# Second cross attention with three banks for its half maxima and its denominators once per batch; inverse roots in fewer operations

## The chip, the cores and the metric

The kernel is one program on one core of one Trainium2 chip. A core has five engines that run their own instruction streams and meet at semaphores: TensorE (PE, with its weight loads shown apart as PEld), VectorE (DVE), ScalarE (ACT), GpSimd (POOL) and SyncE (SP, which here issues every DMA). On-chip data lies in SBUF; matmuls write to PSUM, which has eight banks of 512 fp32 columns on 128 partitions. The metric is the device time of one execution in microseconds.

## The reference

```python
x = x + L0_xattn(layernorm(x), ctx)   # self attention, MLP, first cross attention (1500 keys), MLP
x = x + L0_ffn(layernorm(x))          # 8 experts, top 2, gate and up by SiLU
x = x + L1_xattn(layernorm(x), ctx)   # second cross attention, below
x = x + L1_ffn(layernorm(x))          # causal self attention, 8 experts, top 2, ReLU

def L1_xattn(q, kv, Wq, Wk, Wv, Wo, bo):
    qh, kh, vh = heads(q @ Wq), heads(kv @ Wk), heads(kv @ Wv)      # 16 heads of 64
    attn = softmax(einsum('bhnd,bhmd->bhnm', qh, kh) * 64 ** -0.5)
    out = einsum('bhnm,bhmd->bhnd', attn, vh)
    return out.transpose(0, 2, 1, 3).reshape(B, N, 1024) @ Wo + bo

def layernorm(x, eps=1e-5):
    m, v = mean(x), var(x)
    return (x - m) / sqrt(v + eps)
```

There are 8 batches of 56 tokens with 128 channels, and a context of 1500 keys with 64 channels per batch. All data is fp32. The norms also stand inside the four parts, with their own scales and shifts.

## The kernel before

Every engine's stream is written out by hand, so what runs ahead of what on an engine is the order of the code; between engines only semaphores count. The two cross attentions share their code (`cross(call)`, call 0 and 1).

One batch of a cross attention has 16 x 56 = 896 columns of queries (heads times tokens), in two halves of 448 (h2 = 0, 1), and 1500 keys in 12 tiles of 125. A pair of key tiles is one step. A step n = 6b + i of TensorE computes the scores of step n + 1, the half maxima of the next batch, and then the weighted values of step n. I write i0 to i5 for the step in its batch. A unit is a step's half h2; unit u holds the scores of two key tiles, in PSUM banks 2 h2 and 2 h2 + 1, as three matmul terms (low and high parts: Ql Kh, Qh Kl, Qh Kh; line 1860). In call 1 the row maximum has to be added too. For the units of i0 and i1 that is a fourth term (mrow); for the units of i2 to i5 ("seeded") ScalarE has written the row maxima into the bank before (`seed`, line 962) and three terms add to them.

- ScalarE's order: two exponentials (line 942, PSUM to P, one per unit), then the seeds of the next step, so that scores can't start before both the exponential has read the bank and the seed has been written. Between them it moves the output (line 950), the denominators (line 956) and, in call 1, rounds the keys of the batch after next (line 929).
- The half maxima: TensorE computes scores of queries against half of the 12 key tiles at a time (t = 0, 1, line 1828) into one bank, and VectorE reduces that bank (line 1284). A batch has 11 such pairs. Three of them come ahead (`LEAD`), the rest in the steps. Call 0 walks over three banks with the table `MAX_BANKS`, where bank 7 is left free in steps in which key transposes use it; call 1 has banks 4 and 5 alone, one for each t.
- The row maximum is transposed by TensorE at the start of i4 (line 1838), copied by VectorE to negT (line 1298), and sent by SyncE to mrow and, over DRAM, to the seed row.
- The denominators of call 1: GpSimd adds P of two steps into one sum (lines 709 and 713: three adds for a pair of steps), in two buffers in turn, and TensorE multiplies that sum by ones into bank 7 (line 1893) at the end of each odd step, three times per batch. ScalarE moves bank 7 (line 956), SyncE spreads it, VectorE inverts it (line 1307), SyncE spreads the inverses, and VectorE divides the batch's output (line 1311) in i5 of the next batch.
- `rsqrt` on VectorE: a guess from the exponent bits and three Newton steps of three operations, each of which waits for the one before (`seq`). It stands in twelve norms over tokens (tiles of 112 x 4 numbers) and two times over the context's keys.
- `to_fm` on TensorE transposes a normalised tile for the next product. Before it come filler matmuls (`keep_warm`, line 1572).
- `zero_pads(0)` on GpSimd: sets vals (128 x 4096) and the pads of Pm to zero at the start.

## Time and profile before

| | |
|---|---|
| time, median of 3 runs | 761.07 us (760.76 to 767.77) |
| profiled execution | 765.74 us, of which the span is 763.8 us |
| busy: PE, DVE, ACT, POOL | 687.0, 480.9, 417.4, 322.4 us |
| second cross attention, full batch | steps of some 4 us, six to a batch |
| DMA | 34.65 MB, mean 45 GB/s |

The span is what the profile's clock covers, from the first instruction to the last; the rest of the execution lies around it. Times in rows are microseconds from the start of the span.

### The profile page before, as it was taken

What the parts mean: (1) busy time and instruction counts of PE and PEld (TensorE: products, weight loads), DVE (VectorE), ACT (ScalarE), POOL (GpSimd) and SP (SyncE); (2) the same over time, 40 slices, a digit from 0 to 9 for tenths busy, and PEclk for the clock granted to TensorE, in tenths of its full rate; (3) what the DMA queues carried; (4) which work ended last, traced back from release to release, by engine and by line L of the source; (5) the groups of instructions that cost most, each with busy time, mean ns of one, the idle gap of its engine ahead of it and who ended that gap; (6) DMA issues with size and microseconds to landing.
All of it is one profiled execution on the core that took longest, in us unless ns stands there. A gap on an engine that the chain in (4) does not pass through costs nothing.

```text
span 763.8 us, 11892 instructions
## 1 busy us (share of the span) xinstructions
PE 687.0 (90%) x4388; PEld 424.7 (56%) x4388; DVE 480.9 (63%) x1124; ACT 417.4 (55%) x640; POOL 322.4 (42%) x224
## 2 busy tenths in 40 slices
PE   1878789999999999879999999999999998878894
PEld 0555445555555554558995565555555543535794
DVE  7887986566676622578772855665766502556775
ACT  1632383555555554136653887678667784322781
POOL 4221470221022000203643878888788884001372
PEclk9987867999999999989999999999999999997898
DMA  9600200000000001304331011211121001000520
GB/s 242 130 1 2 66 1 1 1 14 14 14 13 2 14 16 44 105 3 146 129 69 42 1 44 46 57 33 37 47 57 37 15 26 68 0 1 14 166 85 12
DMA packets 26091, 34.65 MB, mean 45 GB/s; under 512 B 9218, under 2 KB 15922, under 8 KB 26034
## 3 DMA queue, kind: packets, MB, share of 16 engines
q1 hardware_dynamic: 26034, 33.90, 15.4%
q8 instruction: 35, 0.57, 0.3%
q14 instruction: 22, 0.18, 0.1%
HBM read 33.39 MB, written 0.34 MB: 44 GB/s over the span
## 4 chain that ended last, share of the span: by engine, by line
PE 72%; DVE 20%; issue 3%; ACT 3%; POOL 1%; DMA 1%; SPq 0%; DVEq 0%; ACTq 0%
PE PS L1881 19%; PE PS L1860 16%; PE PS L1828 9%; PE PS L2025 6%; PE PS L2038 5%; DVE mx L1284 3%; PE PS L1598 2%; PE PS L1612 2%; DVE outs L1311 2%; PE PS L1590 1%; PE PS L1668 1%; PE PS L1893 1%; DVE hat L1128 1%; PE PS L1789 1%; PE PS L1572 1%
## 5 line engine op out<-in xcount | busy, mean ns | idle before, releaser
L1284 DVE TENSOR_REDUCE mx<-PS 128x1 f32<-128x500 f32 (+2 forms) x352 | 210.9, 647 | 102.8 <-PE PS L1828 102.1
L942 ACT ACTIVATE P<-PS 125x896 f32<-125x896 f32 x192 | 168.2, 917 | 118.4 <-PE PS L1860 117.0
L1828 PE MATMUL PS<-Kh,Qh 64*128 64x500 f32 (+1 forms) x448 | 130.6, 386 | 4.7 <-DVE mx L1284 2.0
L713 POOL TENSOR_TENSOR sums<-sums,P 125x896 f32<-125x896 f32 x48 | 101.3, 2111 | 32.9 <-ACT P L942 31.0
L1828 PEld LDWEIGHTS PS<-Kh,Qh 64*128 64x128 f32 x448 | 71.3, 195 | 73.3 <-issue 33.2
L1860 PE MATMUL PS<-Ql,Kh 64*125 64x448 f32 x384 | 99.1, 405 | 0.5 <-ACT PS L962 0.5
L1860 PE MATMUL PS<-Qh,Kh 64*125 64x448 f32 x384 | 88.8, 371 | 0.0
L743 POOL TENSOR_TENSOR wl<-we,wh 128x1024 fp32r<-128x1024 f32 (+1 forms) x16 | 30.2, 1891 | 137.0 <-DVE wh L1381 137.0
L692 POOL TENSOR_TENSOR Kl<-Y,Kh 128x750 fp32r<-128x750 f32 x16 | 29.1, 1825 | 129.1 <-ACT Y L921 113.2
L1881 PE MATMUL PS<-P,craw 125*64 125x448 f32 x384 | 82.8, 552 | 0.0
L1881 PE MATMUL PS<-P,XX 125*64 125x448 f32 x384 | 82.7, 552 | 0.0
L1860 PE MATMUL PS<-Qh,Kl 64*125 64x448 f32 x384 | 79.7, 373 | 0.4 <-DMA Qh<-negT 0.4
L2025 PE MATMUL PS<-xhl,wh 128*128 128x448 f32 x192 | 61.6, 389 | 2.7 <-ACT sg L1052 1.4
L962 ACT ACTIVATE PS<-li2x 125x896 f32<-125x896 f32 x64 | 56.2, 918 | 0.0
L1860 PEld LDWEIGHTS PS<-Ql,Kh 64*125 64x125 f32 x384 | 47.9, 186 | 14.8 <-ACT PS L962 4.2
L709 POOL TENSOR_TENSOR sums<-P 125x896 f32<-125x896 f32 x24 | 51.6, 2149 | 4.0 <-ACT P L942 4.0
L1860 PEld LDWEIGHTS PS<-Qh,Kh 64*125 64x125 f32 x384 | 50.9, 187 | 2.0
L1860 PEld LDWEIGHTS PS<-Qh,Kl 64*125 64x125 f32 x384 | 45.2, 188 | 2.7 <-DMA Qh<-negT 1.1
L1881 PEld LDWEIGHTS PS<-P,craw 125*64 125x64 f32 x384 | 23.3, 136 | 37.1 <-issue 32.9
L1881 PEld LDWEIGHTS PS<-P,XX 125*64 125x64 f32 x384 | 23.5, 136 | 36.2 <-issue 34.3
L2025 PEld LDWEIGHTS PS<-xhl,wh 128*128 128x128 f32 x192 | 38.7, 201 | 7.6 <-ACT sg L1052 1.7
L1394 DVE TENSOR_TENSOR al<-PS,ah 128x448 fp32r<-128x448 f32 x64 | 38.1, 617 | 1.7
(243 smaller groups left out, 1084.2 us busy)
## 6 DMA issues: line engine op xcount, KB each, us to landing
we<-in_W SPq DMA_DIRECT2D x16, 256.0 KB, 3.0
li2x<-maxima SPq DMA_DIRECT2D x8, 437.5 KB
rden<-inverses SPq DMA_DIRECT2D x28, 112.0 KB, 2.8
Y<-in_ctxT SPq DMA_DIRECT2D x8, 375.0 KB, 6.0
we<-in_gp SPq DMA_DIRECT2D x8, 256.0 KB, 2.6
we<-in_up SPq DMA_DIRECT2D x8, 256.0 KB, 2.9
we<-in_dp SPq DMA_DIRECT2D x8, 256.0 KB, 3.9
craw<-in_ctx SPq DMA_DIRECT2D x1, 2016.0 KB
```

What stands on the lines that cost most here:

```text
L709: pool.tensor_tensor(sums[:, m % 2], P[:, 0, :, 0, :], P[:, 0, :, 1, :], ALU.add).then_inc(pair_added, 1)
L713: pool.tensor_tensor(sums[:, m % 2], sums[:, m % 2], P[:, 1, :, t, :], ALU.add).then_inc(pair_added, 1)
L743: pool.tensor_tensor(wl[:, e % 2, 0:first], we[:, e % 2, 0:first], wh[:, e % 2, 0:first].bitcast(f32), ALU.subtract).then_inc(up_split, 1)
L942: sc.activation(P[:, n % 2, h2, :, :], PS[0:KP, 2 * h2:2 * h2 + 2, 0:HALF], ACT.Exp, scale=scale) \
L962: sc.activation(PS[0:KP, 2 * h2:2 * h2 + 2, 0:HALF], seed_row[:, h2 * HALF:(h2 + 1) * HALF].unsqueeze(1).broadcast_to([KP, 2, HALF]), ACT. ...
L1284: v.tensor_reduce(dst, src, AX.X, ALU.max).then_inc(max_read[t], 1)
L1394: v.tensor_tensor(al[:, e % 2, c, :], PS[:, up_bank(call, c), 0:TOK], ah[:, e % 2, c, :].bitcast(f32), ALU.subtract).then_inc(lo_done, 1)
L1828: ins = pe.matmul(PS[:, max_bank(call, b, m, t), k * n:(k + 1) * n], q[:, r * 128:(r + 1) * 128], Kh[64 * t:64 * t + 64, b % 3, o:o + n], ...
L1860: ins = pe.matmul(PS[0:KP, 2 * h2 + t, 0:HALF], lhs[0][64 * t:64 * t + 64, lhs[1], i * KP:(i + 1) * KP] if lhs else one_rows[64 * t:64 * t ...
L1881: ins = pe.matmul(PS[64 * h2:64 * h2 + 64, 6, 0:HALF], values, P[:, i % 2, h2, t, :], start=i == 0 and t == 0, stop=i == KPAIRS - 1 and t ...
L2025: mm = pe.matmul(PS[:, bank, 0:TOK], w[:, e % 2, j, c * 128:(c + 1) * 128], x, start=i == 0, stop=i == 2)
L2038: mm = pe.matmul(PS[:, 4 + e % 2, 0:TOK], w[:, e % 2, c * 128:(c + 1) * 128], x[:, e % 2, c, :], start=i == 0 and c == 0, stop=i == 2 and ...
```

## The change

Four things change. The half maxima of call 1 use the same three-bank table as call 0, bank 7 among them. The denominators of a batch are computed in one go, three groups of four matmuls at the end of i1 of the next batch (of the last batch: as before, in i3, i5 and after the end), from five sums instead of two; for the three more, parts of wA, of xn and yn (now one tensor xy) and of the context's statistics (now one tensor ctx_stats) serve, which are free by then. `rsqrt` has a first step of third order and one Newton step: eight operations instead of ten (nine with the addition of eps ahead of it). vals is zeroed by ScalarE instead of GpSimd.

```diff
+def denominators_at(n):
+    b, i = divmod(n, KPAIRS)
+    if b == BATCH - 1 and i in (3, 5):
+        return [n // 2 - 1]
+    return [KPAIRS // 2 * (b - 1) + j for j in range(KPAIRS // 2)] if b and i == 1 else []
...
-    k = m - LEAD if call == 0 else 0
-    return MAX_BANKS[k // 2 % KPAIRS][k % 2][t] if call == 0 else 4 + t
+    k = m - LEAD
+    return MAX_BANKS[k // 2 % KPAIRS][k % 2][t]
...
+        all_sums = [sums[:, 0], sums[:, 1], halves(wA[0:KP, 0:HQ]), xy[0:KP, :, :], halves(ctx_stats[:, 0:HQ])]
...
             def zero_pads(call):
-                if call == 0:
-                    seq(pool.memset(vals[:, 0:4096], 0.0))
-                else:
+                if call == 1:
...
-                    if m >= 2:
-                        pool.wait_ge(den_ps, m - 1)
-                    pool.tensor_tensor(sums[:, m % 2], P[:, 0, :, 0, :], P[:, 0, :, 1, :], ALU.add).then_inc(pair_added, 1)
+                    if m >= len(all_sums):
+                        pool.wait_ge(den_ps, m - len(all_sums) + 1)
+                    pool.tensor_tensor(all_sums[m % len(all_sums)], P[:, 0, :, 0, :], P[:, 0, :, 1, :], ALU.add).then_inc(pair_added, 1)
...
             load_table(0, ACT.Exp)
+            sc.activation(vals[:, 0:4096], ones[:, 0:1].broadcast_to([128, 4096]), ACT.Identity, scale=0.0) \
+                .then_inc(values_zeroed, 1)
...
-                for _ in range(3):
-                    seq(v.tensor_tensor(tmp, y, y, ALU.mult))
-                    seq(v.scalar_tensor_tensor(tmp, tmp, -0.5, var, ALU.mult, ALU.mult))
-                    seq(v.scalar_tensor_tensor(y, tmp, 1.5, y, ALU.add, ALU.mult))
+                seq(v.tensor_tensor(tmp, y, y, ALU.mult))
+                seq(v.scalar_tensor_tensor(tmp, tmp, 3.0 / 8.0, var, ALU.mult, ALU.mult))
+                seq(v.scalar_tensor_tensor(tmp, tmp, 1.25, tmp, ALU.subtract, ALU.mult))
+                seq(v.scalar_tensor_tensor(y, tmp, 45.0 / 64.0, y, ALU.add, ALU.mult))
+                seq(v.tensor_tensor(tmp, y, y, ALU.mult))
+                seq(v.scalar_tensor_tensor(tmp, tmp, -256.0 / 27.0, var, ALU.mult, ALU.mult))
+                seq(v.scalar_tensor_tensor(y, tmp, 4.0, y, ALU.add, ALU.mult))
...
-                    if call == 0 and (b or m >= 2):
+                    if b or m >= 2:
                         b_, m_, t_ = max_before(b, m, t)
-                        pe.wait_ge(max_read[t_], CHUNKS * b_ + m_ + 1)
-                        if max_bank(call, b, m, t) == 7 and (b >= 2 or m >= LEAD):
+                        pe.wait_ge(max_read[t_], CHUNKS * (b_ + BATCH * call) + m_ + 1)
+                        if max_bank(b, m, t) == 7 and (b >= 2 or m >= LEAD):
                             at, i = divmod((UNITS * (b - 1) + m - LEAD) // 2, KPAIRS)
-                            pe.wait_ge(y_ready, min(2 * at + (4 if i < 2 else 5 if i < 4 else 6), 2 * BATCH))
+                            if call == 0:
+                                pe.wait_ge(y_ready, min(2 * at + (4 if i < 2 else 5 if i < 4 else 6), 2 * BATCH))
+                            elif at > (i < 2):
+                                pe.wait_ge(d_moved, at - (i < 2))
...
                     if i == 0 and b:
                         pe.wait_ge(d_moved, b)
+                    if i == 0 and b < BATCH - 2:
+                        b_, m_ = half_slots(UNITS * (b + 1) + 2)
+                        pe.wait_ge(max_read[1], CHUNKS * (b_ + BATCH) + m_ + 1)
...
-                    if call == 1 and n >= 3 and n % 2:
-                        denominators(n // 2 - 1)
+                    for m in denominators_at(n) if call == 1 else []:
+                        denominators(m)
```

On TensorE, at the end of i1 of batch 1 in call 1, before the change (a name in brackets is a semaphore that the row waits for; in the changed kernel line 1828 is 1844, 1860 is 1876, 1881 is 1897 and 1893 is 1912):

```order
L1860 MATMUL PS<-Qh,Kl 125x448 x2
L1828 MATMUL PS<-Kh,Qh 128x500 [waits max_read_0]
L1860 MATMUL PS<-Qh,Kh 125x448 x2
L1828 MATMUL PS<-Kh,Qh 128x500 [waits max_read_1]
L1893 MATMUL PS<-sums,ones 32x224 [waits pair_added]
L1893 MATMUL PS<-sums,ones 32x224 x3
L1881 MATMUL PS<-P,craw 64x448 [waits p_ready]
```

The same place after the change:

```order
L1876 MATMUL PS<-Qh,Kl 125x448 x2
L1844 MATMUL PS<-Kh,Qh 128x500 [waits max_read_1]
L1876 MATMUL PS<-Qh,Kh 125x448 x2
L1844 MATMUL PS<-Kh,Qh 128x500 [waits max_read_0]
L1912 MATMUL PS<-sums,ones 32x224 [waits max_read_1,pair_added]
L1912 MATMUL PS<-sums,ones 32x224 x3
L1912 MATMUL PS<-sums,ones 32x224 [waits pair_added]
L1912 MATMUL PS<-sums,ones 32x224 x3
L1912 MATMUL PS<-wA,ones 32x224 [waits pair_added]
L1912 MATMUL PS<-wA,ones 32x224 x3
L1897 MATMUL PS<-P,craw 64x448 [waits p_ready]
```

One group of four matmuls has become three, the first of which waits for a read of bank 7 too; the halves now wait for the reader of the bank that they take over, which can be that of the other t.

On TensorE, at the end of i3 of the same batch, before the change:

```order
L1860 MATMUL PS<-Qh,Kh 125x448 x2
L1828 MATMUL PS<-Kh,Qh 128x250 [waits max_read_1]
L1893 MATMUL PS<-sums,ones 32x224 [waits d_moved,pair_added]
L1893 MATMUL PS<-sums,ones 32x224 x3
L1881 MATMUL PS<-P,craw 64x448 [waits p_ready]
```

After the change:

```order
L1844 MATMUL PS<-Kh,Qh 128x250 [waits max_read_1]
L1876 MATMUL PS<-Qh,Kh 125x448 x2
L1844 MATMUL PS<-Kh,Qh 128x250 [waits d_moved,max_read_0]
L1897 MATMUL PS<-P,craw 64x448 [waits p_ready]
L1897 MATMUL PS<-P,craw 64x448 x3
L1854 MATMUL PS<-ident,negm 7x128 [waits negm_ready]
```

The group is gone from i3, and its wait for d_moved now stands ahead of the half maxima that use bank 7.

On GpSimd, at the start of the kernel, before the change:

```order
L646 MEMSET XX 125x36 [waits consts_step]
L651 MEMSET vals 128x4096 [waits consts_step]
L656 MEMSET Pm 128x32x8 [waits consts_step]
L663 TENSOR_TENSOR Pm<-S,mask_later 120x16x56 [waits exp_done] x2
L663 TENSOR_TENSOR Pm<-S,mask_later 120x16x56 [waits pt_ps,exp_done] x2
```

After the change:

```order
L656 MEMSET sel 1x64 [waits consts_step]
L657 MEMSET XX 125x36 [waits consts_step]
L665 MEMSET Pm 128x32x8 [waits consts_step]
L672 TENSOR_TENSOR Pm<-S,mask_later 120x16x56 [waits exp_done] x2
L672 TENSOR_TENSOR Pm<-S,mask_later 120x16x56 [waits pt_ps,exp_done] x2
```

The memset of vals is gone from GpSimd, and that of Pm follows the constants at once; ScalarE does the zeroing behind its first table load.

## Rows read from the trace of the kernel before

**Rows 1.** The page's chain that ended last, shares by engine and by line.

```profile
PE 72%; DVE 20%; issue 3%; ACT 3%; POOL 1%; DMA 1%; SPq 0%; DVEq 0%; ACTq 0%
PE PS L1881 19%; PE PS L1860 16%; PE PS L1828 9%; PE PS L2025 6%; PE PS L2038 5%; DVE mx L1284 3%; PE PS L1598 2%; PE PS L1612 2%; DVE outs L1311 2%; PE PS L1590 1%; PE PS L1668 1%; PE PS L1893 1%; DVE hat L1128 1%; PE PS L1789 1%; PE PS L1572 1%
```

**Rows 2.** Timeline, TensorE, second cross attention: start, duration, instruction, idle before it.

```profile
507.68 0.28 PE L1838 MATMUL PS<-ident,negm 128*7 128x128 f32 x1
...
513.66 0.59 PE L1893 MATMUL PS<-sums,ones 125*32 125x224 f32 x8
514.18 1.72 PE L1881 MATMUL PS<-P,craw 125*64 125x448 f32 x8
...
516.64 0.49 PE L1828 MATMUL PS<-Kh,Qh 64*128 64x500 f32 x1
...
520.36 0.49 PE L1828 MATMUL PS<-Kh,Qh 64*128 64x500 f32 x1
...
524.79 0.38 PE L1828 MATMUL PS<-Kh,Qh 64*128 64x250 f32 x1
...
528.73 0.38 PE L1828 MATMUL PS<-Kh,Qh 64*128 64x250 f32 x1
...
533.05 0.28 PE L1838 MATMUL PS<-ident,negm 128*7 128x128 f32 x1
...
533.97 0.36 PE L1860 MATMUL PS<-Ql,Kh 64*125 64x448 f32 x2
```

**Rows 3.** Timeline, TensorE, first cross attention, starts of i1, i2, i3, i4.

```profile
194.72 0.49 PE L1828 MATMUL PS<-Kh,Qh 64*128 64x500 f32 x1
...
198.25 0.65 PE L1768 MATMUL PS<-ident,XX 125*128 125x125 f32 x4
...
202.85 0.35 PE L1828 MATMUL PS<-Kh,Qh 64*128 64x250 f32 x1
...
206.28 0.43 PE L1768 MATMUL PS<-ident,XX 125*128 125x125 f32 x2
```

**Rows 4.** Timeline, second cross attention, GpSimd and VectorE around the division.

```profile
510.63 4.31 POOL L713 TENSOR_TENSOR sums<-sums,P 125x896 f32<-125x896 f32 x2 [1.83 <-ACT P L942]
...
512.88 2.53 DVE L1311 TENSOR_TENSOR outs<-ostage,rden 128x448 f32<-128x448 f32 x1
...
514.89 1.90 POOL L692 TENSOR_TENSOR Kl<-Y,Kh 128x750 fp32r<-128x750 f32 x1
...
515.34 2.51 DVE L1284 TENSOR_REDUCE mx<-PS 128x1 f32<-128x500 f32 x4
```

**Rows 5.** Timeline, ScalarE, second cross attention, steps i3 and i4.

```profile
530.01 1.71 ACT L942 ACTIVATE P<-PS 125x896 f32<-125x896 f32 x2
531.61 1.77 ACT L962 ACTIVATE PS<-li2x 125x896 f32<-125x896 f32 x2
```

**Rows 6.** One batch's stretch: length, busy PE, PEld, DVE, ACT, POOL, clock, DMA.

```profile
508.00:533.50 25.50, 25.34 (x183) 13.40 (x185) 16.39 (x27) 18.63 (x23) 20.95 (x11) 1.00 0.16 44
```

**Rows 7.** Timeline, start of the kernel: GpSimd's memset, VectorE's second norm, ScalarE.

```profile
8.50 3.55 POOL L651 MEMSET vals<- 128x4096 f32 x1
...
11.40 0.67 DVE L1138 TENSOR_SCALAR rs<-mv 112x4 f32<-112x4 f32 x1
...
12.11 0.33 DVE L1108 TENSOR_SCALAR rs<-rs 112x4 int32<-112x4 int32 x1
...
15.97 0.72 ACT L789 ACTIVATE xn<-PS,cols 128x448 f32<-128x448 f32 x1 [13.67 <-PE PS L1580]
```

**Rows 8.** Timeline, VectorE, the norm in the first MLP.

```profile
63.67 0.17 DVE L1138 TENSOR_SCALAR rs<-mv 112x4 f32<-112x4 f32 x1
...
65.85 1.11 DVE L1128 TENSOR_SCALAR hat<-tb,mv,rs 112x128 f32<-112x128 f32 x4
```

**Rows 9.** Timeline, TensorE, transposes behind filler matmuls in two places.

```profile
310.77 1.08 PE L1580 MATMUL PS<-ident,hat 112*128 112x112 f32 x4 [0.55 <-DVE hat L1128]
...
409.84 0.94 PE L1580 MATMUL PS<-ident,hat 112*128 112x112 f32 x4
```

More of the change, by code:

```diff
@@ L53, in seeds_up_to, with max_bank @@
     return u // UNITS * (UNITS - SEEDED_FROM) + u % UNITS - SEEDED_FROM + 1
-def max_bank(call, b, m, t):
+def max_bank(b, m, t):
     if b == 0:
@@ L69, in max_before @@
     order = order[:order.index((b, m, t))]
-    return [o for o in order if max_bank(0, *o) == max_bank(0, b, m, t)][-1]
+    return [o for o in order if max_bank(*o) == max_bank(b, m, t)][-1]
+def denominators_at(n):
[3 more added lines that the diff above has]
+    return [KPAIRS // 2 * (b - 1) + j for j in range(KPAIRS // 2)] if b and i == 1 else []
 def heads_of_tile(r):
@@ L145, in build_program @@
         rs = sb("rs", [TP, 6, TILES])
-        xn = sb("xn", [128, TOK])
-        yn = sb("yn", [128, TOK])
+        xy = sb("xy", [128, 2, TOK])
+        xn, yn = xy[:, 0, :], xy[:, 1, :]
         wA = sb("wA", [128, 6 * 512])
@@ L173, in build_program @@
         craw = sb("craw", [KP, BATCH * KT, CTX])
[L174 to L177 removed]
+        ctx_stats = sb("ctx_stats", [KP, 10 * BATCH * KT])
+        cmean, crstd = ctx_stats[:, 0:BATCH * KT], ctx_stats[:, BATCH * KT:2 * BATCH * KT]
+        cst = ctx_stats[:, 2 * BATCH * KT:8 * BATCH * KT].rearrange("p (k s) -> p k s", s=6)
+        ctmp = ctx_stats[:, 8 * BATCH * KT:].rearrange("p (a k) -> p a k", a=2)
         mx = sb("mx", [128, HQ_TILES, 4])
@@ L256, in build_program @@
         w_a1 = [wA[:, 1536:2048], wA[:, 2048:2560], wA[:, 2560:3072]]
+        halves = lambda x: x.rearrange("p (h q) -> p h q", h=2)
+        all_sums = [sums[:, 0], sums[:, 1], halves(wA[0:KP, 0:HQ]), xy[0:KP, :, :], halves(ctx_stats[:, 0:HQ])]
         seed_row = li2x[0:KP, 0:HQ]
@@ L712, in add_pair @@
                         pool.wait_ge(pair_added, 3 * m + 1 + t)
-                        pool.tensor_tensor(sums[:, m % 2], sums[:, m % 2], P[:, 1, :, t, :], ALU.add).then_inc(pair_added, 1)
+                        pool.tensor_tensor(all_sums[m % len(all_sums)], all_sums[m % len(all_sums)], P[:, 1, :, t, :], ALU.add).then_inc(pair_added, 1)
             def cross(call):
@@ L1275, in maximum @@
                         v.wait_ge(max_ps[t], g * CHUNKS + m + 1)
-                        bank = max_bank(call, b, m, t)
+                        bank = max_bank(b, m, t)
                         if m < HQ_TILES:
@@ L1815, in max_scores @@
                         pe.wait_ge(qh_ready, HEADS * call + heads_of_tile(m))
-                    if call == 0 and (b or m >= 2):
+                    if b or m >= 2:
                         b_, m_, t_ = max_before(b, m, t)
-                        pe.wait_ge(max_read[t_], CHUNKS * b_ + m_ + 1)
-                        if max_bank(call, b, m, t) == 7 and (b >= 2 or m >= LEAD):
+                        pe.wait_ge(max_read[t_], CHUNKS * (b_ + BATCH * call) + m_ + 1)
+                        if max_bank(b, m, t) == 7 and (b >= 2 or m >= LEAD):
                             at, i = divmod((UNITS * (b - 1) + m - LEAD) // 2, KPAIRS)
-                            pe.wait_ge(y_ready, min(2 * at + (4 if i < 2 else 5 if i < 4 else 6), 2 * BATCH))
-                    elif b == 0 and m >= 2 or b == 1 and m < LEAD:
-                        pe.wait_ge(max_read[t], CHUNKS * g + m - 1)
+                            if call == 0:
+                                pe.wait_ge(y_ready, min(2 * at + (4 if i < 2 else 5 if i < 4 else 6), 2 * BATCH))
+                            elif at > (i < 2):
+                                pe.wait_ge(d_moved, at - (i < 2))
                     elif g:
-                        pe.wait_ge(max_read[t], CHUNKS * g + (m if b else 0))
+                        pe.wait_ge(max_read[t], CHUNKS * g)
                     q = Qh[64 * t:64 * t + 64, b, :, :].rearrange("p h q -> p (h q)")
                     for k, r in enumerate(tiles):
-                        ins = pe.matmul(PS[:, max_bank(call, b, m, t), k * n:(k + 1) * n], q[:, r * 128:(r + 1) * 128],
+                        ins = pe.matmul(PS[:, max_bank(b, m, t), k * n:(k + 1) * n], q[:, r * 128:(r + 1) * 128],
                                         Kh[64 * t:64 * t + 64, b % 3, o:o + n], start=True, stop=True)
@@ L1893, in denominators @@
                         ins = pe.matmul(PS[32 * j:32 * j + 32, 7, 0:QUARTER], ones64[:, 0:32],
-                                        sums[:, n % 2, h2, o:o + QUARTER], start=i == 0, stop=i == KPAIRS // 2 - 1)
+                                        all_sums[n % len(all_sums)][:, h2, o:o + QUARTER], start=i == 0, stop=i == KPAIRS // 2 - 1)
                     ins.then_inc(den_ps, 1)
```

7 lines of the change are left out of this document (2 added, 5 removed).

## Prediction

> **What bounds the kernel now.** I read the chain that ended last first [rows 1]: TensorE holds 72% of it and VectorE 20%, and the lines at its head are those of the two cross attentions: 1881 (weighting of values), 1860 (scores), 1828 (scores for maxima). So an edit pays only where TensorE waits or works longer than it must, or where VectorE's small serial operations stand between two TensorE stretches. Next I read TensorE's own timeline over one batch of the second cross attention [rows 2]. The batch is six steps, which I call i0 to i5 by the step's number in its batch; the row maximum's transpose opens i4. It lasts 533.05 - 507.68 = 25.37 us. Then I read the same steps of the first cross attention, which already has the three-bank table [rows 3], the VectorE and GpSimd rows around the division [rows 4], ScalarE's rows [rows 5], and for the small operations the start of the kernel [rows 7] and one norm [rows 8].
>
> **The norms' roots.** The old root is ten operations, the new one eight. One row to the next: eleven operations between the two rows of [rows 8] take 65.85 - 63.67 = 2.18 us, 0.198 each, since each waits for the one before it. Two fewer give 0.39 us per norm. Twelve norms over tokens stand in the program, and two over the context. Which of them end on the path? In to_fm, TensorE runs filler matmuls and then waits for VectorE's tiles. Where the transpose row has an idle time whose releaser is hat, the norm is late and its gain counts; the smallest such slack is 0.55 us [rows 9], more than 0.39. In the norm ahead of the second cross attention the transposes at 409.84 follow the filler with no idle time [rows 9]: there nothing is gained. The same holds for the two norms and two context roots ahead of the first cross attention, where the filler before the transposes at 90.81 covers them (it too follows without idle time). That leaves nine: two at the start, one in the first MLP, one in the second, two in the experts' part, one after the second cross attention, one after the last self attention, one at the end. 9 x 0.39 = **3.5 us**. The Trainium skill (VectorE: DVE Perf Modes, on the TRN2 errata) gives (N + 151) / 0.96 ns for an fp32 tensor_tensor, which is 0.16 us for four elements; by it alone nine norms would give 2.9 us. I keep the row's spacing, which includes the wait.
>
> **The zeroing of vals.** GpSimd's memset takes 3.55 us from 8.50 and VectorE's tensor_scalar issued at 11.40 takes 0.67 us, to the memset's end; the one at 12.11, beside the memset of Pm, takes 0.33 [rows 7]. The same two forms take 0.17 [rows 8]. Both are in the second norm, on the path. With the big memset on ScalarE and the small one over by then, 0.50 + 0.16 = **0.7 us**. ScalarE's 4096 columns are not in the trace. The nearest row is an 896-column activation of 0.9 us [rows 5]; at four and a half times its columns this is about 4 us. It starts at about 2.3 us, and ScalarE has nothing before the first move at 15.97, after 13.67 us idle [rows 7]: cost nothing. Uncovered it would be 4 us. GpSimd's next work is far later, so nothing is gained there.
>
> **Three banks for the half maxima.** This should make the second cross attention's steps like the first's. In i1 the first takes 198.25 - 194.72 = 3.53 us [rows 3], the second 524.79 - 520.36 = 4.43 with one group of denominators, whose length is 514.18 - 513.66 = 0.52 [rows 2]: without it 3.91, so 0.38 is lost to waits for a bank. In i3 the first takes 3.43 and the second 4.32 - 0.52 = 3.80: 0.37 lost. i2 has banks 4 and 5 in both tables: nothing.
> In i5 and i0 it is the division of the former batch. It waits in VectorE's queue until GpSimd's add ends at 510.63 + 4.31 = 514.94 and ends at 515.41 [rows 4]; only then come the reduces from 515.34, and TensorE's second half maximum of i0 starts at 516.64 [rows 2], after the second of them. In the new table that half needs bank 5, which is the first of those reduces, over near 515.97. So it starts, and i0 ends, 0.64 us earlier. Free of waits it would start 0.3 us after i0 does, and i0, with the denominators gone from i5, near 514.18 + 1.65 (the weighting, issue to issue) - 0.52 = 515.31, so at 515.6: **0.4 us of stall stays**. The Trainium skill (SBUF — State Buffer, Who interferes with whom) says that a VectorE instruction with two SBUF inputs is shut out for the whole of a GpSimd instruction that reads SBUF. By it the division stays blocked as now; if it slipped ahead, the 0.4 us would go too.
>
> **Denominators.** Three groups move to i1: +1.04 us there, -0.52 in i3 and in i5. The work is the same. Their first waits: GpSimd's last add of the batch ended at 514.94 and i1's end is over 7 us later, so pair_added costs nothing. The added wait on max_read asks for the bank-7 half of i1. By the first cross attention's pace TensorE reaches the denominators 1.88 us into i1, and two reduces of 0.63 behind a 0.4 us matmul are over at 1.7: nothing, by a margin of 0.2. Behind it on TensorE stand the weighting and all later scores. The wait for d_moved in i3 has all of i2 as cover (3.94 us). On GpSimd the five sums drop a wait that did not bind. It is busy 20.95 of 25.5 us [rows 6], below 24.8.
>
> **What is late next: ScalarE's seeds.** From i1 to i4 ScalarE alternates two exponentials and two seed copies without a gap, and TensorE needs both seeds. The seeds from 531.61 end at 533.38 [rows 5], 8.59 us after i2 begins at 524.79. TensorE's second unit of i4 wants the second 0.92 us into i4. Now that is 533.97, after it; with i3 shorter by 0.89 it is 533.08. So i4 stalls **about 0.33 us**.
> Per full batch: i1 -0.38 + 1.04, i3 -0.37 - 0.52, i4 +0.33, i5 and i0 -0.64, sum **-0.54**: 24.83 us. Five such batches (1 to 5) give -2.7. Batch 0 has no denominators left and no division: -0.38 - 0.89 - 0.52 + 0.33 = -1.46. Batch 6 has no halves in i4 to i0: +0.66 - 0.89 + 0.33 - 0.52 = -0.42. The last batch takes three groups instead of one in i1, +1.04, and can't win it back: it has no half maxima, so ScalarE's pair of exponentials and pair of seeds, 1.71 + 1.77 us [rows 5], is longer than TensorE's own work in a step, and each later pair of exponentials starts as much later as i2 does. Together -2.7 - 1.46 - 0.42 + 1.04 = **-3.5 us**.
>
> **Sum.** -3.5 - 0.7 - 3.5 = -7.7 us on the profiled execution of 765.74 us (span 763.8). The median of the runs is 761.07, and all the pieces are fixed durations, so 761.07 - 7.7 = **753.4 us**, 1.0% faster.
>
> **Rivals.** (a) The stalls that I leave in don't come: the division falls ahead of GpSimd's add, or the seeds keep up. For it: the two adds of the row at 510.63 take 2.15 each, so the second began near 512.78, 0.1 us ahead of the division [rows 4], and a small shift flips that. Against it: the divisions of the batches before and after have rows like that one, 2.5 us each, so the order is stable. It gives 0.73 more in five batches and 0.33 in two: -12 us, 749 us. (b) The steps end with ScalarE or SyncE and the cross attention gives nothing: a pair of exponentials and a pair of seeds is 3.5 us of ScalarE, so i2, i3 and i4 can't go below it plus a hand-over, and SyncE issues the loads of inverses ahead of mrow, which lands later against i5 when i4 starts sooner. Then only the small operations count: 756.9 us. (c) Slower: the division, now elsewhere against GpSimd's row of adds, is caught behind one operation more. GpSimd goes from its last add straight to the low keys, 1.9 us [rows 4]. Each of six batches would then hold TensorE 1.9 us longer in i0: -7.7 + 11.4 = +3.7, 764.8 us. It decides once the division is issued after 514.94 by today's times, 2 us later than now; nothing that I see moves it so far. (d) The change does less than it says: the filler matmuls take the norms' gain. The slacks of [rows 9] say no; if it were half, 755.2 us, inside the range.
>
> **How the numbers follow.** About 1% is what a measurement of this kernel can tell from no change; the bound here is 753.5 us. Forecast 0.50, (a) 0.22, (b) with (d) 0.22, (c) 0.06. The forecast sits on the bound, so somewhat more than half of it counts as faster, with all of (a): faster 0.50. (c) ends 0.5% slower, inside 1% unless it holds a batch twice: slower 0.03, within 1% 0.47. The range takes (a) and (b) with a microsecond or two of the small unknowns around them, and leaves (c) out: 748 to 759 us.
>
> **What the new profile would show.** Right: the second tensor_scalar norm row near 10 us at 0.17; two fewer small rows per norm; a batch of about 24.8 us between row-maximum transposes; three groups of denominators in a row in i1, about 1.5 us; i3 near 3.4; a hold of about 0.3 us on seeds in i4; divisions still at 2.5 us. What would make it wrong: VectorE as a releaser ahead of the denominators, ScalarE's seeds holding i2 or i3 too, mrow's load as releaser in i5, or divisions of 0.6 us.

## The result and the profile after

The changed kernel takes 755.66 us (median of four runs, 753.06 to 756.28) against 764.42 us for the kernel before on the same chip: a ratio of 0.9893, interval 0.9858 to 0.9927. The forecast was 753.4 us. The medians of the kernel before differ from chip to chip and call to call (761.07, 764.42, 764.65, 763.17, 762.91), more than many of the edits are worth. Two slow executions, one of e7_keys at 759.35 us and one of e4_filler_before at 1251.32 us, count in the medians below but not in the ratios or the table by clock; why the second took so long is open. The profiled executions are 765.74 us before and 755.63 us after, their spans 763.8 and 753.9 us: **-9.9 us where -7.7 was forecast**.

The page's chain of the changed kernel, by engine and by line; it answers to [rows 1]:

```profile
PE 72%; DVE 16%; ACT 6%; issue 3%; POOL 2%; DMA 1%; SPq 0%; DVEq 0%; ACTq 0%; POOLq 0%
PE PS L1897 18%; PE PS L1876 15%; PE PS L1844 9%; PE PS L2044 7%; PE PS L2057 5%; DVE mx L1299 3%; PE PS L1613 3%; PE PS L1605 3%; PE PS L1587 2%; ACT PS L971 1%; PE PS L1912 1%; PE PS L1683 1%; PE PS L1804 1%; ACT P L951 1%; PE PS L1783 1%
```

VectorE's share falls from 20 to 16%, and ScalarE's seeds (line 971) are new among the lines.

The same batch of the second cross attention as in [rows 2], TensorE's timeline (start, duration, instruction, idle before it). Starts of i4, i5, i0, i1, i2, i3 and again i4:

```profile
503.12 0.28 PE L1854 MATMUL PS<-ident,negm 128*7 128x128 f32 x1
503.58 0.47 PE L1876 MATMUL PS<-Ql,Kh 64*125 64x448 f32 x2 [0.18 <-ACT PS L971]
...
507.10 0.49 PE L1844 MATMUL PS<-Kh,Qh 64*128 64x500 f32 x1
...
511.32 0.49 PE L1844 MATMUL PS<-Kh,Qh 64*128 64x500 f32 x1
...
511.96 0.49 PE L1844 MATMUL PS<-Kh,Qh 64*128 64x500 f32 x1
...
515.67 0.49 PE L1844 MATMUL PS<-Kh,Qh 64*128 64x500 f32 x1
...
517.61 0.59 PE L1912 MATMUL PS<-sums,ones 125*32 125x224 f32 x8
517.99 0.59 PE L1912 MATMUL PS<-wA,ones 125*32 125x224 f32 x8
518.36 0.59 PE L1912 MATMUL PS<-xy,ones 125*32 125x224 f32 x8
518.88 1.72 PE L1897 MATMUL PS<-P,craw 125*64 125x448 f32 x8
520.53 0.38 PE L1844 MATMUL PS<-Kh,Qh 64*128 64x250 f32 x1
...
524.47 0.38 PE L1844 MATMUL PS<-Kh,Qh 64*128 64x250 f32 x1
```

The next row maximum starts at 527.89, so the batch is 24.77 us (25.37 before, 24.83 forecast). Issue to issue, the three sets take 518.88 - 517.61 = 1.27 us, 0.38 and 0.37 for the first two. The hold at 503.58 is the one on ScalarE's seeds that the prediction expects in i4. i0's second half starts 0.64 us after its first: that is the stall left behind the division, whose row is as long as in [rows 4] (VectorE, same stretch):

```profile
508.81 2.51 DVE L1326 TENSOR_TENSOR outs<-ostage,rden 128x448 f32<-128x448 f32 x1
511.24 3.74 DVE L1299 TENSOR_REDUCE mx<-PS 128x1 f32<-128x500 f32 x6
```

The start of the kernel, against [rows 7]: VectorE's second norm and ScalarE.

```profile
10.86 0.17 DVE L1153 TENSOR_SCALAR rs<-mv 112x4 f32<-112x4 f32 x1
11.06 0.17 DVE L1119 TENSOR_SCALAR rs<-rs 112x4 int32<-112x4 int32 x1
...
2.20 3.60 ACT L1004 ACTIVATE vals<-ones 128x4096 f32<-128x4096 f32 x1
14.36 1.34 ACT L798 ACTIVATE xy<-PS,cols 128x448 f32<-128x448 f32 x2 [8.55 <-PE PS L1595]
```

Both small operations take 0.17 us, and the zeroing took 3.60 us (estimated at 4) of ScalarE's idle time.

**Where the 9.9 us are.** I cut both timelines of TensorE at the same instructions and subtract the lengths (us; the last two columns are single parts of the change, run by themselves, below):

| stretch | before | after | difference | cross part alone | roots alone |
|---|---|---|---|---|---|
| to the first transposes | 14.74 | 13.13 | -1.61 | +0.05 | -0.23 |
| to the transposes of the second MLP | 296.03 | 297.87 | +1.84 | +0.15 | +1.54 |
| those to the filler matmuls behind the next product | 11.18 | 9.48 | -1.70 | 0.00 | -1.69 |
| two norms of the first experts' part, with the work between | 14.00 | 13.21 | -0.79 | +0.01 | -0.79 |
| from there to the transposes ahead of the second cross attention | 73.89 | 73.83 | -0.06 | -0.95 | -0.11 |
| those to the first row maximum | 25.71 | 25.31 | -0.40 | 0.00 | -0.40 |
| first to last row maximum (seven batches) | 173.62 | 169.39 | -4.23 | -3.89 | +0.09 |
| last row maximum to the denominators' broadcast | 30.60 | 31.11 | +0.51 | +0.30 | -0.03 |
| from there to the last self attention's transposes | 18.51 | 18.13 | -0.38 | -1.47 | -0.38 |
| last self attention | 36.92 | 34.12 | -2.80 | -2.11 | -2.69 |
| its end to the experts' transposes | 6.69 | 6.31 | -0.38 | -0.04 | -0.38 |
| rest | 61.91 | 62.01 | +0.10 | -1.45 | -0.63 |

The cross attention is -3.7 (forecast -3.5). The steady -0.38 to -0.40 are norms, and the two norms with -0.79 are as forecast. What the forecast has no term for is -1.70, -2.80 and +1.84; in the last of these the sum even has two norms, -0.78, and their idle times did fall by 0.40 each (2.06 to 1.66 and 0.55 to 0.15 us). The trace shows the three as one thing, TensorE's granted clock. The loss of +1.84 lies between the first transposes and the first row maximum of the first cross attention, 101.08 us before and 103.49 after (from there to the second MLP's transposes it is 194.95 and 194.38). That part, before and then after (stretch, length, busy PE, PEld, DVE, ACT, POOL, clock, DMA share, GB/s):

```profile
14.00:116.00 102.00, 81.07 (x499) 49.82 (x499) 84.93 (x283) 48.63 (x91) 36.65 (x28) 0.81 0.21 50
```

```profile
14.00:116.00 102.00, 81.82 (x495) 51.35 (x494) 81.04 (x266) 48.56 (x91) 36.45 (x28) 0.76 0.20 50
```

Three stretches of the last self attention, before and then after:

```profile
660.00:668.00 8.00, 6.75 (x44) 3.16 (x44) 4.74 (x8) 5.44 (x10) 0.00 (x0) 0.79 0.00 0
668.00:680.00 12.00, 9.98 (x70) 4.46 (x70) 6.28 (x8) 2.93 (x4) 0.00 (x0) 0.86 0.01 1
680.00:695.20 15.20, 11.97 (x136) 9.30 (x134) 6.51 (x17) 4.88 (x8) 0.00 (x0) 0.77 0.00 1
```

```profile
653.17:661.00 7.83, 6.26 (x49) 2.92 (x49) 5.45 (x9) 5.42 (x10) 0.00 (x0) 1.00 0.00 1
661.00:673.00 12.00, 9.03 (x75) 4.59 (x75) 6.90 (x8) 4.70 (x7) 0.00 (x0) 1.00 0.01 1
673.00:685.60 12.60, 10.32 (x126) 8.55 (x125) 5.17 (x14) 3.12 (x6) 0.00 (x0) 0.72 0.00 1
```

VectorE and ScalarE are busy for 17.53 and 13.25 us before and 17.52 and 13.24 after; TensorE needs 28.70 us before and 25.61 after for the same matmuls.

### The profile page after: what moved, and what is told of

The parts are those of the page before. It is cut to its first block, busy times and chain, and to the rows that moved or that the text cites. A ratio compares the mean times of both kernels' runs of the same rounds, so it can differ in the third digit from the quotient of the medians.

```text
span 753.9 us, 11894 instructions
## 1 busy us (share of the span) xinstructions
PE 678.4 (90%) x4388; PEld 424.5 (56%) x4388; DVE 474.1 (63%) x1096; ACT 421.6 (56%) x641; POOL 318.5 (42%) x223
## 4 chain that ended last, share of the span: by engine, by line
PE 72%; DVE 16%; ACT 6%; issue 3%; POOL 2%; DMA 1%; SPq 0%; DVEq 0%; ACTq 0%; POOLq 0%
PE PS L1897 18%; PE PS L1876 15%; PE PS L1844 9%; PE PS L2044 7%; PE PS L2057 5%; DVE mx L1299 3%; PE PS L1613 3%; PE PS L1605 3%; PE PS L1587 2%; ACT PS L971 1%; PE PS L1912 1%; PE PS L1683 1%; PE PS L1804 1%; ACT P L951 1%; PE PS L1783 1%
## 5 line engine op out<-in xcount | busy, mean ns | idle before, releaser
L1844 PE MATMUL PS<-Kh,Qh 64*128 64x500 f32 (+1 forms) x448 | 127.5, 382 | 3.9 <-DVE Ql L1283 1.6
L722 POOL TENSOR_TENSOR sums<-sums,P 125x896 f32<-125x896 f32 x20 | 42.5, 2123 | 11.0 <-ACT P L951 9.9
L1897 PEld LDWEIGHTS PS<-P,XX 125*64 125x64 f32 x384 | 23.4, 136 | 36.1 <-issue 34.2
L1056 ACT ACTIVATE ah<-PS 128x448 fp32r<-128x448 f32 x64 | 33.1, 548 | 8.0 <-DVE PS L1403 6.3
```

Of the source, the lines that this page charges most:

```text
L722: pool.tensor_tensor(all_sums[m % len(all_sums)], all_sums[m % len(all_sums)], P[:, 1, :, t, :], ALU.add).then_inc(pair_added, 1)
L1056: sc.activation(ah[:, e % 2, c, :], PS[:, up_bank(call, c), 0:TOK], ACT.Identity).then_inc(hi_done, 1)
L1844: ins = pe.matmul(PS[:, max_bank(b, m, t), k * n:(k + 1) * n], q[:, r * 128:(r + 1) * 128], Kh[64 * t:64 * t + 64, b % 3, o:o + n], start= ...
L1897: ins = pe.matmul(PS[64 * h2:64 * h2 + 64, 6, 0:HALF], values, P[:, i % 2, h2, t, :], start=i == 0 and t == 0, stop=i == KPAIRS - 1 and t ...
```

## The experiments

### Round 1: one part at a time

**e1_cross** is the kernel before with the three banks, the five sums and the denominators once per batch, with old roots and GpSimd's zeroing.

> The kernel before with the second cross attention's part of the change alone (three banks, denominators once per batch, five sums). Theory: the span falls by 3.7 us (in the traces of before and after the cross attention accounts for 3.7 us between the first batch's row maxima and the last batch's denominators), full batches take 24.8 us instead of 25.4, and TensorE's granted clock in the 12 us after the last cross attention's norm stays at 0.86 as before, since the norm ahead of it is as long as before. Rival: the cross attention's part also raises that clock (by where it puts the stretch in time), and the span falls by 6 us or more.

756.29 us, ratio 0.9901 (0.9863 to 0.9938); span 754.4. The cross attention gives 3.6 us as the theory says (seven batches 169.73 us, and +0.3 in the last). The whole gives more: from its transposes to the first scores the last self attention takes 8.54 us (8.16 before), but the rest of it 26.27 against 28.76. So the rival is right about the span, and the shorter norm isn't needed for a gain there, though in the first 12 us of that attention the clock is 0.86, as the theory has it. How much of this is the clock of one execution, the second round and the table by clock show.

**e2_roots**, the new root alone:

```diff
-                for _ in range(3):
-                    seq(v.tensor_tensor(tmp, y, y, ALU.mult))
...
+                seq(v.tensor_tensor(tmp, y, y, ALU.mult))
+                seq(v.scalar_tensor_tensor(tmp, tmp, 3.0 / 8.0, var, ALU.mult, ALU.mult))
+                seq(v.scalar_tensor_tensor(tmp, tmp, 1.25, tmp, ALU.subtract, ALU.mult))
...
```

> The kernel before with the shorter inverse root alone (seven dependent operations instead of nine in each of nine norms). Theory: 0.4 us for each of nine norms, 3.5 us, and the last self attention 2.0 to 2.8 us shorter besides, since TensorE's idle ahead of the transposes falls from 1.30 to 0.90 us and its clock is then granted in full for the projections: the span falls by 5.5 to 6.3 us. Rival: the clock there has nothing to do with the norm; the span falls by 3.5 us and the six projection matmuls keep their 3.85 us.

757.87 us, ratio 0.9907 (0.9871 to 0.9944), span 758.1: 5.7 less than before. 0.38 to 0.40 us come at each norm from the experts' part to the one behind the last self attention, and 2.7 us in that attention. The first two together gave only 0.23. VectorE's second norm shows why: its first operation is stopped until the memset ends at 8.69 + 3.52 = 12.21, however early it is issued. Rows of GpSimd and of VectorE in this kernel:

```profile
10.93 1.31 DVE L1142 TENSOR_SCALAR rs<-mv 112x4 f32<-112x4 f32 x1
...
8.69 3.52 POOL L651 MEMSET vals<- 128x4096 f32 x1
```

**e3_zeroing**, the move of the zeroing alone:

```diff
-                if call == 0:
-                    seq(pool.memset(vals[:, 0:4096], 0.0))
...
+            sc.activation(vals[:, 0:4096], ones[:, 0:1].broadcast_to([128, 4096]), ACT.Identity, scale=0.0) \
+                .then_inc(values_zeroed, 1)
```

> The kernel before with the zeroing of the values moved from GpSimd to ScalarE alone. Theory: the first transposes start 0.7 us earlier (VectorE's norm no longer waits for GpSimd's memset), and the span falls by 0.7 us. Rival: ScalarE's 3.6 us of zeroing in the place of its idle time delays the first moves, and nothing is gained or up to 1 us lost.

761.43 us, ratio 0.9968 (0.9942 to 0.9995), span 760.4. The first transposes start at 13.78, 0.96 us earlier. With e2's 0.23 that makes 1.19 by single parts and 1.61 together: each part clears what held up the other.

**e4_filler_before** puts one more filler ahead of the last self attention in the kernel before.

```diff
-            WARM_L1 = (3, 5)
+            WARM_L1 = (4, 5)
```

> The kernel before with one more filler matmul (0.8 us, no result used) on TensorE ahead of the transposes of the last self attention, where it idles 1.30 us. If the granted clock explains the unforecast 2 to 3 us, the stretch from those transposes to the experts' part falls from 35.2 us to 32.2 to 33.2 us, the six projection matmuls from 3.85 to 2.5 us, and the span by 2 to 3 us. If the gain comes from elsewhere in the chain, the filler changes nothing or costs up to 0.3 us.

763.42 us, ratio 0.9995 (0.9968 to 1.0022): no gain to be measured. In its trace the projections did get faster as the theory says, transposes to first scores 6.84 us against 8.16. The rest of the attention, 28.89 us against 28.76, did not, and so the stretch is 35.7 us and not the 32.2 to 33.2 expected. Its span, 763.3 us, also holds a start that is 2.85 us later (17.59 against 14.74), long before the place of the edit. TensorE's timeline here, and then before and after: transposes, then the six projection matmuls.

```profile
658.64 1.08 PE L1580 MATMUL PS<-ident,ta 112*128 112x112 f32 x4 [0.55 <-DVE ta L1128]
660.36 2.52 PE L1612 MATMUL PS<-xn,wA 128*128 128x448 f32 x6 [0.63 <-ACT xn L787]
```

```profile
658.28 1.08 PE L1580 MATMUL PS<-ident,ta 112*128 112x112 f32 x4 [1.30 <-DVE ta L1128]
660.00 3.85 PE L1612 MATMUL PS<-xn,wA 128*128 128x448 f32 x6 [0.63 <-ACT xn L787]
```

```profile
651.46 1.09 PE L1595 MATMUL PS<-ident,ta 112*128 112x112 f32 x4 [0.90 <-DVE ta L1143]
653.17 2.52 PE L1627 MATMUL PS<-xy,wA 128*128 128x448 f32 x6 [0.63 <-ACT xy L796]
```

### Round 2: the changed kernel again, and three edits on it

**e5_after_again** is the changed kernel, no edit.

> The changed kernel again, beside the other edits of it, as their base. Theory (the steps of the sum plus clock luck of the last self attention): 753 to 757 us, full batches of the second cross attention 24.77 us; the stretch from the last self attention's transposes to the transposes of the experts' part need not be 40.4 us as in the first profile, since TensorE's granted clock falls there at other places from run to run. Rival: the 2.8 us gained there belong to the change and are there again in every run.

753.4 us, ratio 0.9875 (0.9843 to 0.9906), span 748.7. Batches again 24.77 us, the last self attention 34.24 us. So the gain there came twice; but e7_keys and e8_denominators_early, which are the same program in that place, took 37.75 and 37.20 us. e7_keys has the changed kernel's short idle time and yet the slow projections:

```profile
647.41 1.08 PE L1595 MATMUL PS<-ident,ta 112*128 112x112 f32 x4 [0.91 <-DVE ta L1143]
649.13 4.22 PE L1627 MATMUL PS<-xy,wA 128*128 128x448 f32 x6 [0.63 <-ACT xy L796]
```

The theory that the idle time of 1.30 or 0.90 us decides there has fallen. The last self attention takes 34.8 to 37.4 us in the six profiles with the old root, where the profile before was among the long ones. With the new root it takes 34.1 to 34.2 us in five of eight and 34.9 to 37.8 in three. A part of the gain may belong to the shorter norm, then, but no pair of profiles shows it.

**e6_division** moves the division on VectorE (in both cross attentions, as the loop is shared):

```diff
-                    if b and at == 10:
+                    if b and at == 11:
                         divide(b - 1)
```

> The changed kernel with the division of a batch's outputs one slot later on VectorE, behind the reduces of the next slot instead of ahead of them. Theory of the stall behind the division: a full batch falls from 24.77 by 0.3 to 0.4 us (the second half of the first pair's slot starts 0.64 us after the first; it would start 0.2 after), 2 us in all. Rival: the same 2.5 us stand ahead of the reduces of the next slot and move the stall there; full batches stay within 0.1 us of 24.77.

750.59 us, ratio 0.9842 (0.981 to 0.9873), span 748.1. The seven batches take 167.23 us instead of 169.4 to 169.7, the single ones 24.2 to 24.4 (one 24.84, the first 21.08): more than the theory's 0.3 to 0.4 each in most, as the division itself got shorter. It now starts 0.37 us before GpSimd's adds end. VectorE in that batch, and GpSimd:

```profile
505.23 1.26 DVE L1299 TENSOR_REDUCE mx<-PS 128x1 f32<-128x500 f32 x2 [0.39 <-PE PS L1844]
506.41 0.85 DVE L1326 TENSOR_TENSOR outs<-ostage,rden 128x448 f32<-128x448 f32 x1
...
502.50 4.28 POOL L722 TENSOR_TENSOR xy<-xy,P 125x896 f32<-125x896 f32 x2 [1.43 <-ACT P L951]
506.74 1.89 POOL L701 TENSOR_TENSOR Kl<-Y,Kh 128x750 fp32r<-128x750 f32 x1
```

The adds end at 506.78 and the division at 507.26, 0.48 later. In the changed kernel's batch the adds end at 510.84 and the division at 511.32, again 0.48 later, but it had started 2.03 us ahead of that end instead of 0.37. Six of the eight divisions of the second cross attention, the five of full batches among them, in the changed kernel and in this one (count, busy us, mean ns, idle before):

```profile
L1326 DVE TENSOR_TENSOR outs<-ostage,rden 128x448 f32<-128x448 f32 x6 | 13.7, 2286 | 3.9 <-DMA rden<-inverses 3.9
```

```profile
L1326 DVE TENSOR_TENSOR outs<-ostage,rden 128x448 f32<-128x448 f32 x6 | 6.6, 1104 | 4.0 <-DMA rden<-inverses 4.0
```

**e7_keys** copies the next keys one pair of units earlier on ScalarE:

```diff
-                        if call == 1 and at == 5:
+                        if call == 1 and at == 3:
                             keys_loaded(b + 2)
```

> The changed kernel with ScalarE's copy of the next keys (0.82 us) one pair earlier, in front of the exponentials where ScalarE idles 1.2 us, so that the seeds of the fifth pair come 0.8 us earlier. Theory: TensorE's hold on the seeds there (0.17 us seen, 0.45 us from the slot's start to the first score against 0.2 without) goes, full batches fall by 0.2 to 0.35 us, the span by 1.5 to 2.5 us. Rival: the copy delays the exponentials it now stands ahead of, and the weighting waits: nothing is gained or 0.5 us a batch lost.

752.01 us, ratio 0.9845 (0.9803 to 0.9888), span 754.1. Full batches fall from 24.77 to 24.66 us, about half of the least that the theory gave. No row here says what keeps the rest, and in time the gain doesn't show: at equal clock (below) this kernel is where the changed one is.

**e8_denominators_early** computes two sets of the seventh batch in that batch's last two steps:

```diff
+    if b == BATCH - 1:
+        return [n // 2 + 2 - KPAIRS // 2] if i == 1 else []
+    if b == BATCH - 2 and i in (4, 5):
+        return [KPAIRS // 2 * b + i - 4]
```

> The changed kernel with two of the seventh batch's three sets of denominator matmuls done in that batch's last two slots, where no maxima are computed, instead of in the eighth batch's second slot. Theory: TensorE waits for the exponentials and seeds there anyway (its holds of 0.17 and 0.37 us), so 0 to 0.5 us are gained between the last row maxima and the last denominators (31.1 us in the changed kernel). Rival: single sets cost 0.5 us each instead of 0.37, and 0.3 us are lost.

752.71 us, ratio 0.988 (0.9842 to 0.9919). The stretch is 31.50 us against 31.11 and 30.91: the rival's 0.3 lost (0.4 to 0.6).

### Round 3: both edits, the denominators alone, and the clock once more

**e9_both** has the edits of e6_division and e7_keys.

> The changed kernel with the division one slot later and the keys one pair earlier, both at once. Theory: they take away different stalls (the division's 0.5 us a full batch, the keys' 0.1 us), so the seven batches between the first and the last row maxima take 167.23 less 0.6, 166.6 us, against 169.4 to 169.8 in the changed kernel, and the span's mean is 2.5 to 3 us under the changed kernel's. Rival: one is hidden behind the other, and it is no faster than the later division alone (167.2 us).

750.84 us, ratio 0.9835 (0.9812 to 0.9858), span 745.9, the shortest span of all. The seven batches take 166.70 us, the sum of both effects. It is 1.65% under the kernel before by the ratio. Its interval overlaps that of e5_after_again (0.9843 to 0.9906) by a little, and by time alone it can't be told from e6_division; what shows it ahead of the changed kernel is the 2.7 to 3.0 us in the batches of the trace.

**e10_batched_only** keeps the two banks and does the denominators once per batch from five sums:

```diff
-                    if call == 1 and n >= 3 and n % 2:
-                        denominators(n // 2 - 1)
+                    for m in denominators_at(n) if call == 1 else []:
+                        denominators(m)
```

> The kernel before with the denominators once per batch from five sums, the half maxima left in two banks. Theory of the sum's step by step account: the three holes that a set of denominators left behind go, the hold at the maxima of two banks stays, so the seven batches gain 1.5 to 2.5 of the 3.9 us that both together gain (173.62 to 171.1 to 172.1). Rivals: the banks do nothing by themselves and the batches come to 169.7 already; or the denominators alone gain nothing since the maxima's waits fill the place (173.0 or more).

765.67 us, ratio 1.0023 (0.9999 to 1.0046). The theory and the first rival missed; the second rival, 173.0 or more, holds, but the batches take 174.80 us, 1.2 more than before, and a loss stood in no theory. TensorE in one batch: row maximum, start of i5, score with mrow, starts of i0, i1, i2.

```profile
507.44 0.28 PE L1848 MATMUL PS<-ident,negm 128*7 128x128 f32 x1
...
511.01 0.49 PE L1838 MATMUL PS<-Kh,Qh 64*128 64x500 f32 x1
...
512.54 0.47 PE L1870 MATMUL PS<-mrow,one_rows 64*125 64x448 f32 x2 [0.42 <-DMA mrow<-negT]
...
515.87 0.49 PE L1838 MATMUL PS<-Kh,Qh 64*128 64x500 f32 x1 [0.16 <-DVE mx L1294]
...
520.17 0.49 PE L1838 MATMUL PS<-Kh,Qh 64*128 64x500 f32 x1
...
525.36 0.38 PE L1838 MATMUL PS<-Kh,Qh 64*128 64x250 f32 x1
```

i1 is 5.19 us, 0.76 more than the 4.43 of [rows 2]. i3 gives 0.5 back, but i5 gives nothing: it is 515.87 - 511.01 = 4.86 us as before (516.06 - 511.18 = 4.88), though 0.52 us of denominators have left it. The row maxima's load is late there (0.42), and the division and the two reduces behind it end when they ended. So the denominators' move by itself costs 0.3 us a full batch where the division sets the end of i5 and i0, as it does with two banks (e12_division_before). Both moves together gain 3.9 us in the batches. How much of that the three banks give alone, and whether the denominators' move adds to it or takes from it there, is not shown: no run has the banks without that move.

**e11_fewer_fillers** takes one filler away ahead of the second MLP's transposes in the changed kernel.

```diff
-            WARM_MLP = (2, 4)
+            WARM_MLP = (2, 3)
```

> The changed kernel with one filler matmul fewer ahead of the transposes of the second MLP, behind the first cross attention: TensorE idles 0.95 us there instead of 0.15, and nothing else moves. Theory: the idle time decides the granted clock behind it. Kernels with 0.55 us there took 4.97 us for the eight matmuls that follow in three profiles of four, those with 0.15 took 3.27 in six of six; this one takes 4.97, and the 1.7 us are lost again. Rival: the clock falls there by where the stretch lies in time; it stays at 3.27.

755.51 us, ratio 0.9891 (0.9864 to 0.9917). The clock fell, as the theory says. But this is one profile, and with 0.55 us of idle time it fell in half of them (below). In time the two kernels can't be told apart (755.51 against 755.66 and 753.4 us); at equal clock (below) this one is 2.3 us behind, with an error of about 1. This kernel's transposes and the eight matmuls, then the changed kernel's:

```profile
307.21 1.08 PE L1595 MATMUL PS<-ident,hat 112*128 112x112 f32 x4 [0.91 <-DVE hat L1143]
309.11 4.90 PE L1605 MATMUL PS<-xy,li2x 128*128 128x448 f32 x8 [0.82 <-ACT xy L798]
```

```profile
311.00 1.08 PE L1595 MATMUL PS<-ident,hat 112*128 112x112 f32 x4 [0.15 <-DVE hat L1143]
312.90 3.27 PE L1605 MATMUL PS<-xy,li2x 128*128 128x448 f32 x8 [0.82 <-ACT xy L798]
```

Over the 4.90 us the granted clock was 0.66; over the changed kernel's 3.27 us it was 1.00.

**e12_division_before** is the kernel before with e6_division's edit.

> The kernel before with the division one slot later on VectorE, and nothing of the change. Theory: the division takes 0.85 us instead of 2.5 us there too, since GpSimd is idle at that point, and the stall behind it goes: the seven batches of the second cross attention fall by 1 to 2.5 us from 173.62. Rival: with two banks the maxima wait for the reduces anyway, and less than 0.5 us is gained. In both, the eight matmuls behind the first cross attention take 4.97 us as in the kernel before (0.55 us idle ahead), unless that is luck.

758.2 us, ratio 0.9937 (0.9913 to 0.9961), span 762.1. The seven batches take 170.71 us, 2.9 less: more than the theory's range, with two banks as well. The five divisions of full batches average 1.04 us where they took 2.52. The eight matmuls behind the first cross attention took 3.27 us, with 0.55 us idle ahead; over all profiles of this study they took 4.97 in three of six with 0.55 us idle, 3.27 in all seven with 0.15, and 4.90 in the one with 0.91.

### The runs by clock

Every run lists its span and its mean granted clock. Within each kernel the span falls as the clock rises, by 4.3 us for 0.01 of clock (one slope fitted to all the runs). The clock of the 57 runs of the kernel before goes from 0.928 to 0.948, and it explains most of their scatter: 2.3 us of standard deviation as measured, 1.3 at equal clock. Worked out at a clock of 0.941 for all, against before:

| kernel | runs | difference at equal clock, us |
|---|---|---|
| changed kernel, both calls | 10 | -8.8 |
| one filler fewer on the changed kernel | 4 | -6.5 |
| cross part alone | 6 | -4.4 |
| roots alone | 6 | -4.4 |
| zeroing alone | 10 | -1.4 |
| one filler more on before | 11 | +0.3 |
| denominators alone | 12 | +2.0 |
| division later on before | 12 | -3.3 |
| division later on the changed kernel | 6 | -11.2 |
| keys earlier on the changed kernel | 5 | -8.8 |
| division later and keys earlier | 5 | -12.4 |
| last denominators early on the changed kernel | 6 | -8.0 |

Each has an error of some 0.3 to 0.9 us, and a mean clock weighs idle and busy time alike, so this is a guide and no measurement of its own.

## Why the prediction was right, and where it was not

The sign was right and the time was 2.3 us off: the result, 1.07% faster, lies about on the bound on which the forecast stood. The sum was 2.2 us short of the profiled difference, and that it came so close is partly luck: the clock, which it leaves out, cost 2.6 us in one place of these two profiles and gave 4.5 in two others.

- **Norms' roots**: the size was right, 0.39 us a norm. The count was not. "In the norm ahead of the second cross attention the transposes follow the filler with no idle time: there nothing is gained" failed: that norm gives 0.40 us in the changed kernel and in e2_roots. [rows 9] held the answer: the four transposes at 409.84 take 0.94 us there, and in e2_roots 0.55, since the last tiles of hat came while the group ran. A wait inside a group of records has no idle time in front of it. The same transposes in e2_roots:

```profile
408.56 0.55 PE L1584 MATMUL PS<-ident,hat 112*128 112x112 f32 x4
```

"The same holds for the two norms and two context roots ahead of the first cross attention" rests on the one profile too. Its transposes there, and those of e1_cross, which has the old root:

```profile
90.81 0.66 PE L1580 MATMUL PS<-ident,hat 112*128 112x112 f32 x4
```

```profile
89.30 1.08 PE L1590 MATMUL PS<-ident,hat 112*128 112x112 f32 x4 [0.90 <-DVE hat L1138]
```

In five of the six profiles with the old root (all but the one that was read) this norm is late, by 0.32 to 0.90 us, and the transposes start 5.17 to 5.27 us after the fillers begin. With the new root seven of eight have no idle time there, and these seven take 3.93 to 4.65 us; e6_division takes 5.39. The fillers' own clock is in these lengths too. The pair before and after can't show a gain (4.64 and 4.65 us), so the norm was counted at nothing by the luck of one profile.

At the start the first norm's 0.39 is real only once the memset is gone (e2_roots).
- **Zeroing**: forecast -0.7, measured -0.96 alone. With two norms it was to be -1.5, and is -1.61.
- **Three banks, denominators**: -3.7 for -3.5. By steps, against [rows 2]: i1 +0.43 (forecast +0.66; the three sets take 1.27 us, not 1.56), i3 -0.90 (-0.89), i5 and i0 -0.61 (-0.64), i4 +0.48 (+0.33). Batch 0 gained less than its 1.46: up to its i3 it is 0.97 us where the sum has 1.27, and from there to the next row maximum 0.24 where it has 0.42. From the last row maximum to the broadcast the sum has +0.33 - 0.52 + 1.04 = +0.85, and 0.51 were lost (0.30 in e1_cross). The two nearly cancel.
- **Division**: it stayed at 2.5 us behind GpSimd's adds, as forecast, and the 0.4 us of stall stayed. That part of rival (a) did not come; e6_division shows what it was worth: 0.5 us a full batch, with the division at 0.85 us. The Trainium skill (SBUF — State Buffer, Who interferes with whom) has it blocked for the whole of a GpSimd instruction that reads SBUF; the trace agrees, with 0.48 us from that instruction's end to its own in both kernels. Rival (c), caught behind one operation more, did not come.
- **Seeds**: the hold came, 0.17 to 0.18 us on the first seed and more behind it.
- **Missing term**: TensorE's granted clock. It moved the profiled difference by about -1.9 us: +1.84 where the sum has -0.78 for two norms, so +2.6, and -1.70 and -2.80. The rest of the 2.2 us is the uncounted norm (-0.4), the cross attention (-0.2), the start (-0.1) and the last stretch, which has +0.10 where the sum has a norm (+0.5). Much of it is luck of a single execution: in kernels that are the same there, the stretch up to the second MLP's transposes takes from 293.0 to 297.9 us and the last self attention from 34.1 to 37.8. Part of it may belong to the change: the 1.7 us behind the second MLP's norm are gained in all seven profiles with the shorter root and its normal fillers, but also in three of the six with the old root, so the means differ by 0.85 us. e11_fewer_fillers lost them with idle time added alone, in one profile. The prediction's "all the pieces are fixed durations" was the wrong step: the eight matmuls behind the second MLP's norm took 4.97 or 3.27 us, with the clock at 0.50 to 0.72 where they were slow.
- **Base**: the forecast was set against a median of 761.07; later medians of the same kernel were 762.91 to 764.65. A ratio of 0.9893 on 761.07 gives 752.9 us, half a microsecond from the forecast.

By the table at equal clock e2_roots and e1_cross give about 1 us more than their steps. For e2_roots the norm ahead of the first cross attention can be a part of that; how large, and why e1_cross does the same, stays open.

## What to carry to other kernels

Look at what GpSimd is doing when a two-input VectorE operation is issued: one slot later, by the end of GpSimd's row, the same division took a third of the time in most batches, and this one number gave 2.3 and 2.9 us of the second cross attention where the rewrite gave 3.7. An edit that moves work into one place (the denominators) can cost by itself, as in e10_batched_only; a run of each part alone, the banks too, would say what it is worth beside the other. Whether a wait is hidden depends on the clock of the one execution that is read, so count norms over several profiles; and a wait inside a group of records shows only in the group's length.

## What the runs showed of the hardware

- The granted clock behind idle time is not fixed by that idle time: with 0.55 us of it, the same eight matmuls took 4.97 us in three profiles and 3.27 us in three. In the kernel before, the window in the middle shows it at its lower level, 1.2 GHz. The Trainium skill (TensorE: Matmul & The Clock Gate, Part 1) says that one kernel's slow matmuls differ from run to run; the scatter of the last self attention, 34.1 to 37.8 us, agrees.

```profile
312.00:314.00 2.00, 1.33 (x2) 0.66 (x3) 1.93 (x4) 0.62 (x1) 0.38 (x1) 0.72 0.00 0
314.00:316.00 2.00, 2.00 (x4) 1.01 (x3) 0.14 (x1) 0.75 (x2) 2.00 (x1) 0.50 0.03 8
316.00:318.00 2.00, 1.64 (x4) 0.38 (x2) 0.00 (x0) 1.47 (x3) 2.00 (x2) 0.92 0.12 42
```

- GpSimd's memset stops a VectorE operation of four elements to the memset's very end: 0.17 us free (changed kernel), 0.67 and 1.31 us when it started 0.65 and 1.28 us ahead of the end (before, e2_roots). The memset has no input and the operation only one tensor input, so it is not only GpSimd's reads, and not only two-input operations of VectorE, that meet.
- Three sets of denominator matmuls in a row cost 0.38, 0.37 and 0.52 us, one alone 0.52 [rows 2].
